# Second factor's rows moved by five transfers within SBUF, first factor selected at step 2, layer 2's weights one chunk later

## The chip, the cores and the metric

One core of a Trainium2 chip runs the whole program. The metric is device time in microseconds (us) of one execution. The kernel before takes 242.34 us, the median of three runs (242.28 to 242.69).

## The reference, cut to what matters

Each of 512 examples has 39 table rows of 16 numbers (the features, called X0 below). Two layers of products follow (a compressed interaction network), then three small dense layers.

```python
e = stack([tbl_f[ids[:, f]] for f in range(39)], axis=1)     # (512, 39, 16)
X0 = Xi = e
for W in (W0, W1):                                          # W0 (39*39, 128), W1 (39*128, 128)
    z = einsum('bmd,bnd->bdmn', X0, Xi).reshape(512, 16, 39 * Xi.shape[1])
    Xi = einsum('bdp,po->bod', z, W)                        # (512, 128, 16)
    res.append(Xi)
z = concatenate(res, axis=1).sum(-1)                        # (512, 256)
h = relu(concatenate([z, dense_ctx], 1) @ W_top1 + b_top1)  # 512 wide
h = relu(h @ W_top2 + b_top2)                               # 256 wide
y = h @ W_top3
```

## The kernel before

**Tiles, chunks, steps.** The 512 examples are four tiles of 128, each tile four chunks of 32 examples. A chunk is 32 examples by 16 dimensions, 512 columns. Layer 1 of a chunk takes seven steps (`PT`), 112 steps in all (`STEPS`). Step s belongs to chunk s // 7 and tile s // 28. In the text, chunk 0 is the first.

**A step.** The products of pairs of features stand on 128 partitions. For each partition, five features are chosen (`_factors`): two of them are the *factors* a and b, kept in SBUF (`factors`, a ring of three chunks), and three are the *selections*, which TensorE writes to two PSUM banks (`select`, line 914). In step u of a chunk VectorE multiplies factor a (u even) or b (u odd) by a selection (`multiply`, line 756). In step 6 a is squared. ScalarE rounds the product (line 555), VectorE takes the remainder (`rest_z`, line 766), and TensorE, five steps later (`LAG`), multiplies both with the weights in three matmuls (`layer1`, lines 934 to 936). In tile 0 three of seven steps are multiplied without rounding (line 929).

**The two factors before the change.** Both are selected by a TensorE matmul of a 0/1 matrix with the tile's features (`fill_factor`, line 901) into one PSUM bank (`turn_bank`), and copied by ScalarE to SBUF (`take_factor`, line 447). For chunk i + 1, b is filled at step 3 of chunk i (`FILL_B`) and a at step 4 (`FILL_A`). As both use the same bank, the second fill waits until ScalarE has copied the first. At a tile's first chunk the features come late, so that a is filled at step 24 or 25 of the tile before (`A_AT`) and b one step later (`B_AT`). Chunk 0's factors are filled ahead of step 0 into banks of their own, and this stays.

**Layer 2.** For each chunk, layer 1's sum is copied (`take_xi`), transposed on TensorE (`turn_xi`) and copied again (`take_xit`). `g_block` (line 961, steps 15 and 18 after the chunk's start) multiplies it with the features laid out in blocks (`diag`), and ScalarE copies the result (`take_g`, line 564). When a tile is complete, `layer2` (line 978) multiplies it with W1, from step 40 (tile 0), 68 and 96.

**Order.** Each engine has its list of work written out by hand, step by step, in loops over s, and engines wait on semaphores. So an instruction that waits holds up everything behind it on its engine. ScalarE in a step: round, embed, keep, line, take_g, take_xi, take_xit, take_factor, take_x. TensorE in a step: select, turn_x, turn_xi, g_block, layer2, fill_factor, layer1, and the fill of a tile's first chunk last. VectorE: multiply(s), rest_z(s - 2), and in places the splitting of the next tile's features (`rest_hi`, `rest_mid`), which waits for gathers.

**Transfers.** SyncE (SP) issues all transfers but the gathers. Its loop goes by chunks: at chunk i it waits until layer 1 of chunk i - 1 has begun, then at a tile's first chunk it writes the tile's features to DRAM and reads them back as `diag` in eight transfers (`spread_lines`), and at chunks 0, 1, 2 it loads a third of W1 each (`W1_PIECES`), at chunk 3 the weights of the dense layers. GpSimd (POOL) gathers table rows, one transfer a feature (line 368).

Of the kernel before, what the change touches and what calls it, by code (L numbers as in the profile page):

```python
# [23 lines left out]
F = 39  # L24
# [3 lines left out]
P = 128  # L28
TILES = B // P
# [49 lines left out]
HB = SB // 2  # L79
FILL_A = 4  # L80
FILL_B = 3
EMBED_AT = [8, SPT + 2]
# [4 lines left out]
A_AT = [0, 24, 25, 25]  # L87
B_AT = [0, 25, 26, 26]
S2_AT = SPT - PT + G_AT[-1] + 1
# [22 lines left out]
def chunk_at(s, offset):  # L112

    i, rest = divmod(s - offset, PT)
    return i if rest == 0 and 0 <= i < CHUNKS else None


def build(nc, ids, row_numbers, small_tables, tables, order, dense_t, w0_pair, w0_mirror, w1,
# [30 lines left out]
    with ctx:  # L149
# [6 lines left out]
        def sem(name):  # L156
            return ctx.enter_context(nc.semaphore(name))
# [127 lines left out]
        lined = sem("lined")  # L285
        line_out = [sem(f"line_out{j}") for j in range(TILES)]
        w0_summed = sem("w0_summed")
        w0_rounded = sem("w0_rounded")
# [32 lines left out]
        for s in range(STEPS):  # L321
            bt, v = divmod(s, SPT)
            if bt + 1 < TILES:
                for k, at in enumerate(X_AT[bt + 1]):
                    if v == at:
                        fills[0].append(("x", bt + 1, k))
            if (i := chunk_at(s, FILL_B)) is not None and (i + 1) % CPT:
                fills[0].append(("b", i + 1, 0))
            if (i := chunk_at(s, FILL_A)) is not None and (i + 1) % CPT:
                fills[0].append(("a", i + 1, 0))  # L330
            if bt + 1 < TILES and v == A_AT[bt + 1]:
                fills[0].append(("a", CPT * (bt + 1), 0))
            if bt + 1 < TILES and v == B_AT[bt + 1]:
                fills[0].append(("b", CPT * (bt + 1), 0))
        fill = {job: (k, n) for k, jobs in enumerate(fills) for n, job in enumerate(jobs)}

        def after(sems, *job):

            k, n = fill[job]
            return sems[k], n + 1  # L340

        def turn_bank_of(*job):

            return turn_banks[fill[job][0]]

        line_pieces = [sum(len(groups[b]) for b in range(t)) for t in range(TILES + 1)]

# [27 lines left out]
        def _(sp):  # L375
# [16 lines left out]
            def spread_lines(bt):  # L392
# [6 lines left out]
                for b in range(SB):  # L399
                    sp.dma_start(diag[b * D:(b + 1) * D, bt % 2, :, b % HB, :],  # L400
                                 lines[bt, b::SB].rearrange("r d m -> d r m")).then_inc(diag_in[bt % 2], 16)

            sp.wait_ge(zeroed, 4)
            sp.wait_ge(ones_set, 1)
            for i in range(CHUNKS):
                if i:
                    sp.wait_ge(l1_used, PT * (i - 1) + 1)
                if i % CPT == 0:
                    spread_lines(i // CPT)
                if i == CTX_CHUNK:  # L410
                    sp.wait_ge(ctx_zeroed, 1)
                    for lo in range(0, CTX_ROWS, 32):
                        sp.dma_start(ctx_whole[lo:lo + DC, 0, :], dense_t).then_inc(ctx_in, 16)
                        sp.dma_start(ctx_whole[lo:lo + DC, 1, :], wt1[2 * P:2 * P + DC, :]).then_inc(ctx_in, 16)
                if i < W1_PIECES:
                    if i == 0:
                        sp.wait_ge(looked_up, first_match[-1])
                    m = slice(i * F // W1_PIECES, (i + 1) * F // W1_PIECES)
                    sp.dma_start(w1_sb[:, m, :], w1.rearrange("(m n) o -> n m o", n=O)[:, m, :]).then_inc(w1_in, 16)
                if i == W1_PIECES:  # L420
                    sp.dma_start(wt1_sb[:], wt1[0:2 * P, :].rearrange("(k p) h -> p k h", p=P)).then_inc(mlp_in, 16)
                    sp.dma_start(wt2_sb[:], wt2.rearrange("(k p) h -> p k h", p=P)).then_inc(mlp_in, 16)
                    sp.dma_start(wt3_sb[:], wt3).then_inc(mlp_in, 16)
                    sp.dma_start(bt1_sb[:], bt1).then_inc(mlp_in, 16)
                    sp.dma_start(bt2_sb[:], bt2).then_inc(mlp_in, 16)
# [5 lines left out]
        def _(act):  # L431
# [8 lines left out]

            def take_factor(name, i):

                act.wait_ge(*after(turn_filled, name, i, 0))
                if i >= F_RING:
                    act.wait_ge(product, PT * (i - F_RING + 1))
                k = fill[name, i, 0][0]
                nc.scalar.activation(factors[:, i % F_RING, "ab".index(name), :], turn_banks[k],  # L447
                                     ACT.Copy).then_inc(turn_taken[k], 1)
# [95 lines left out]
            take_x(0, 0, signal=chunk0_taken)  # L544
            take_factor("a", 0)
            take_x(0, 0, first=CB)
# [43 lines left out]
            for s in range(LAST):  # L590
# [37 lines left out]
                if (i := chunk_at(s, TURN_XI)) is not None:  # L628
                    take_xit(i)
                if (i := chunk_at(s, FILL_B)) is not None and (i + 1) % CPT:  # L630
                    take_factor("b", i + 1)
                if (i := chunk_at(s, FILL_A)) is not None and (i + 1) % CPT:
                    take_factor("a", i + 1)
                if bt + 1 < TILES:
                    for k, at in enumerate(X_AT[bt + 1]):
                        if v == at:
                            take_x(bt + 1, k)
                    if v == A_AT[bt + 1]:
                        take_factor("a", CPT * (bt + 1))
                    if v == B_AT[bt + 1]:  # L640
                        take_factor("b", CPT * (bt + 1))
                if s >= MLP_AT and (s - MLP_AT) % 2 == 0 and (s - MLP_AT) // 2 < H1T + H2T:
# [12 lines left out]
        def _(dve):  # L655
# [79 lines left out]
            def multiply(s):  # L735
# [11 lines left out]
                k, j = u % 2, u // 2  # L747
                if u < 2:
                    dve.wait_ge(*after(turn_taken, "ab"[u], i, 0))
                one = factors[:, i % F_RING, k, :]  # L750
# [83 lines left out]
        def _(pe):  # L834
# [61 lines left out]
            def fill_factor(name, i):  # L896

                turn_free(name, i, 0)
                features_there(i)
                k = fill[name, i, 0][0]  # L900
                nc.tensor.matmul(turn_banks[k], sel[:, SELECTS + "ab".index(name), :], columns(i // CPT, i % CPT),  # L901
                                 start=True, stop=True).then_inc(turn_filled[k], 1)
# [175 lines left out]
            for s in range(LAST):  # L1078
# [14 lines left out]
                if 0 <= tile < TILES - 1 and k < S2_STEPS[tile]:  # L1093
                    layer2(tile, F * k // S2_STEPS[tile], F * (k + 1) // S2_STEPS[tile])
                if (i := chunk_at(s, FILL_B)) is not None and (i + 1) % CPT:
                    fill_factor("b", i + 1)
                if (i := chunk_at(s, FILL_A)) is not None and (i + 1) % CPT:
# [5 lines left out]
                if bt + 1 < TILES and v == A_AT[bt + 1]:  # L1103
                    fill_factor("a", CPT * (bt + 1))
                if bt + 1 < TILES and v == B_AT[bt + 1]:
                    fill_factor("b", CPT * (bt + 1))
                if s >= MLP_AT and (s - MLP_AT) % 2 == 0 and (s - MLP_AT) // 2 < H1T + H2T:
# [25 lines left out]
def _factors():  # L1133
# [31 lines left out]
    assert len(seen) + F == PAIRS and all(n < m for n, m in seen)  # L1165
    return factors, pairs, second


# [69 lines left out]
```

## Time and profile before

| | |
|---|---|
| median of three runs | 242.34 us (242.28 to 242.69) |
| the profiled execution | 242.69 us, of which the span of its instructions is 240.8 us |
| mean granted TensorE clock | 0.986 of full speed |
| TensorE busy | 216.6 us (90%) |
| VectorE busy | 179.7 us (75%) |
| ScalarE busy | 169.6 us (70%) |

A row of the timeline gives start, duration, engine, line, operation and operands. Brackets hold the idle time of the engine just before it and what ended that wait. TensorE's matmuls are pipelined: one may start before the one ahead of it has ended, so the cost of one more is read from the distance of starts. SPq are the issues of transfers by SyncE.

### The profile page before, as it was taken

The page shows a single profiled execution, that of the slowest core. Times are in us where ns is not written, and L with a number is a line of the kernel's source. Part 1 is how long each engine was busy: PE and PEld are TensorE (multiplying, and loading weights), DVE is VectorE, ACT ScalarE, POOL GpSimd, SP SyncE. Part 2 cuts the span into 40 slices and gives each one's busy share as a digit, 9 for nine tenths or more (in the row PEclk, how much of TensorE's full clock was granted, in tenths as well). Part 3 has the DMA queues.
Part 4 walks back from the last instruction along what each step waited for, and adds up shares of the span by engine and source line. Part 5 has one row for each costly group of instructions (what it writes and reads, how often), then busy time and mean ns, then how long its engine had stood idle before and what let it go on. Part 6 is the DMA issues. An engine that isn't in the chain of part 4 may idle for free.

```text
span 240.8 us, 4930 instructions
## 1 busy us (share of the span) xinstructions
PE 216.6 (90%) x1817; PEld 160.9 (67%) x1817; DVE 179.7 (75%) x304; ACT 169.6 (70%) x299; POOL 103.0 (43%) x102
## 2 busy tenths in 40 slices
PE   3779776869789987999999699999999999999996
PEld 3779753435445556776777377677767778778795
DVE  1688998997869899979687998969799686532010
ACT  4996864786868988697869888796867575385003
POOL 4778777677767777574666643000000000000000
PEclk9999899999999997999999999999999999999999
DMA  5961010279522400100240000003000000000000
GB/s 137 193 125 11 8 9 8 72 170 283 152 65 68 56 7 11 33 7 8 63 60 8 4 5 7 0 16 83 14 0 3 0 0 0 4 0 0 3 0 0
DMA packets 21743, 10.19 MB, mean 42 GB/s; under 512 B 11368, under 2 KB 20605, under 8 KB 21720
## 3 DMA queue, kind: packets, MB, share of 16 engines
q1 hardware_dynamic: 18584, 9.08, 16.2%
q0 software_dynamic: 3136, 0.81, 4.0%
q8 instruction: 14, 0.23, 0.4%
q14 instruction: 9, 0.07, 0.1%
HBM read 8.57 MB, written 1.31 MB: 41 GB/s over the span
## 4 chain that ended last, share of the span: by engine, by line
PE 66%; DVE 14%; ACT 9%; issue 7%; DMA 3%; DVEq 0%; ACTq 0%; POOLq 0%
PE s_bank L978 15%; PE g_bank L961 8%; PE l_bank L934 6%; PE l_bank L936 6%; PE l_bank L935 6%; DVE w_sb L692 4%; PE b_bank L914 3%; PE l_bank L929 3%; DVE z L756 3%; PE l_bank L942 2%; DVE z_lo L766 2%; DMA feat<-tbl,ids_sb 2%; PE turn_bank L901 2%; PE l_bank L932 1%; PE turn_bank L879 1%
## 5 line engine op out<-in xcount | busy, mean ns | idle before, releaser
L368 POOL DMA_INDIRECT feat<-tbl,ids_sb x98 | 102.8, 1049 | 43.8 <-PE l_bank L936 17.8
L555 ACT ACTIVATE z_hi<-z 128x512 fp32r<-128x512 f32 x100 | 61.5, 631 | 9.8 <-DVE z L756 6.3
L756 DVE TENSOR_TENSOR z<-factors,b_bank 128x512 f32<-128x512 f32 x84 | 57.3, 682 | 14.1 <-ACT factors L447 11.6
L766 DVE TENSOR_TENSOR z_lo<-z,z_hi 128x512 fp32r<-128x512 f32 x84 | 57.6, 686 | 2.8 <-ACT z_hi L555 2.7
L978 PE MATMUL s_bank<-g,w_sb 128*128 128x128 f32 x312 | 48.9, 284 | 2.6 <-ACT g L564 2.6
L978 PEld LDWEIGHTS s_bank<-g,w_sb 128*128 128x128 f32 x312 | 43.4, 194 | 8.6 <-issue 5.2
L934 PE MATMUL l_bank<-z_hi,w_hi 128*128 128x512 f32 x84 | 42.5, 506 | 0.0
L564 ACT ACTIVATE g<-g_bank 128x640 f32<-128x640 f32 x32 | 22.4, 701 | 18.8 <-PE g_bank L961 18.8
L936 PE MATMUL l_bank<-z_hi,w_lo 128*128 128x512 f32 x84 | 33.5, 399 | 0.0
L935 PE MATMUL l_bank<-z_lo,w_hi 128*128 128x512 f32 x84 | 33.3, 396 | 0.0
L961 PEld LDWEIGHTS g_bank<-diag,xit 64*128 64x128 f32 x256 | 18.3, 186 | 12.9 <-issue 11.3
L961 PE MATMUL g_bank<-diag,xit 64*128 64x160 f32 x256 | 26.1, 322 | 0.5 <-ACT g L564 0.4
L447 ACT ACTIVATE factors<-turn_bank 128x512 f32<-128x512 f32 x30 | 17.9, 595 | 6.5 <-PE turn_bank L901 5.0
L914 PE MATMUL b_bank<-xs,sel 117*128 117x512 bf16 x48 | 18.6, 388 | 1.4 <-DVE direct_z L756 0.8
L936 PEld LDWEIGHTS l_bank<-z_hi,w_lo 128*128 128x128 f32 x84 | 16.0, 190 | 3.6
L934 PEld LDWEIGHTS l_bank<-z_hi,w_hi 128*128 128x128 f32 x84 | 16.3, 194 | 3.0 <-issue 2.1
L935 PEld LDWEIGHTS l_bank<-z_lo,w_hi 128*128 128x128 f32 x84 | 16.3, 194 | 0.7
L901 PE MATMUL turn_bank<-xs,sel 117*128 117x512 bf16 x30 | 11.6, 387 | 4.9 <-ACT factors L447 4.9
L587 ACT ACTIVATE g<-b_bank,bt_sb 128x384 f32<-128x384 f32 (+1 forms) x8 | 3.7, 473 | 15.7 <-PE b_bank L1019 11.0
L914 PEld LDWEIGHTS b_bank<-xs,sel 117*128 117x128 bf16 x48 | 4.7, 98 | 13.4 <-issue 9.2
L929 PE MATMUL l_bank<-direct_z,w0p 128*128 128x512 f32 x24 | 12.6, 605 | 0.0
L766 DVE TENSOR_TENSOR z_hi<-z,z_hi 39x512 fp32r<-39x512 f32 x16 | 11.0, 690 | 0.5
(180 smaller groups left out, 316.9 us busy)
## 6 DMA issues: line engine op xcount, KB each, us to landing
w_sb<-w SPq DMA_DIRECT2D x3, 832.0 KB
feat<-tbl,ids_sb POOLq DMA_INDIRECT x98, 2.4
lines<-line SPq DMA_DIRECT2D x4, 320.0 KB, 2.2
diag<-lines SPq DMA_DIRECT2D x32, 40.0 KB, 2.2
wt_sb<-wt SPq DMA_DIRECT2D x2, 512.0 KB
g<-small SPq DMA_DIRECT2D x1, 770.0 KB
g<-small SPq DMA_DIRECT2D x1, 448.0 KB
w0p<-w_pair SPq DMA_DIRECT2D x1, 448.0 KB
```

Source lines behind the costliest of these rows:

```text
L368: nc.gpsimd.indirect_dma_start(feat[:, bt % 2, n * D:(n + 1) * D], None, tables[order[n]], bass.IndirectOffsetOnAxis(ids_sb[:, bt, order[n ...
L555: nc.scalar.activation(z_hi[:, s % RING, :], z[:, at, :], ACT.Copy).then_inc(rounded, 1)
L564: nc.scalar.activation(to.rearrange("p m (k q) -> p m k q", k=2), g_bank[:, :, 0:GS * HB * GW].rearrange("p k (q m) -> p m k q", m=GW), AC ...
L756: nc.vector.tensor_tensor(target, one, other, ALU.mult).then_inc(product, 1)
L766: nc.vector.tensor_sub(low[rows, s % RING, :], z[rows, SPLITS[s] % Z_RING, :], z_hi[rows, s % RING, :].bitcast(f32)).then_inc(remainder, 1)
L914: nc.tensor.matmul(b_bank[q % B_RING][:], sel[:, j, :], columns(*divmod(i, CPT)), start=True, stop=True).then_inc(selected, 1)
L929: nc.tensor.matmul(bank[:], w0p[:, t, :], direct_z[:, (s - SPLITS[s]) % WHOLE, :], start=u == 0, stop=False).then_inc(l1_used, 1)
L934: nc.tensor.matmul(bank[:], w0_hi[:, t, :], z_hi[:, t, :], start=u == 0, stop=False)
L935: nc.tensor.matmul(bank[:], w0_hi[:, t, :], z_lo[:, t, :], start=False, stop=False)
L936: nc.tensor.matmul(bank[:], w0_lo[:, t, :], z_hi[:, t, :], start=False, stop=False).then_inc(l1_used, 1)
L961: last = nc.tensor.matmul(g_banks[h][:, q * HB * GW:(q + 1) * HB * GW], xit[rows, i % 2, r * P:(r + 1) * P], diag[rows, bt % 2, c * SUBS + ...
L978: last = nc.tensor.matmul(s2_bank[:, 0:P], w1_sb[:, order[m], :], g[:, bt % 2, m, :], start=m == 0, stop=m == F - 1)
```

## The change

Factor b is no longer selected on TensorE and copied on ScalarE, but for chunk 0. The features of b's rows all stand among a's rows of the same chunk, shifted, and so b's 128 rows are copied from a's rows in SBUF by five transfers of 39, 25, 39, 14 and 11 rows of 2 KB (the last with every fourth row as source). SyncE issues them for chunk i + 1 at the head of chunk i, behind a wait for a's copy; VectorE's step 1 of a chunk waits for all five. Factor a is filled at step 2 in place of step 4; at tile boundaries at the same step as before. The loads of W1 move from SyncE's chunks 0, 1, 2 to 1, 2, 3, and the dense layers' weights from chunk 3 to 4.

```diff
-FILL_A = 4
-FILL_B = 3
+FILL_A = 2
-B_AT = [0, 25, 26, 26]
+        b_in = [sem(f"b_in{j}") for j in range(F_RING)]
-            if (i := chunk_at(s, FILL_B)) is not None and (i + 1) % CPT:
-                fills[0].append(("b", i + 1, 0))
-            if bt + 1 < TILES and v == B_AT[bt + 1]:
-                fills[0].append(("b", CPT * (bt + 1), 0))
+        b_pieces = _second_rows()
+            def spread_b(i):
+                sp.wait_ge(*after(turn_taken, "a", i, 0))
+                a, b = (factors[:, i % F_RING, k, :] for k in range(2))
+                for to, end, start, step in b_pieces:
+                    sp.dma_start(b[to:end, :], a[start:start + (end - to - 1) * step + 1:step, :]).then_inc(b_in[i % F_RING], 16)
             for i in range(CHUNKS):
                 if i:
                     sp.wait_ge(l1_used, PT * (i - 1) + 1)
+                if i + 1 < CHUNKS:
+                    spread_b(i + 1)
                 if i % CPT == 0:
                     spread_lines(i // CPT)
...
-                if i < W1_PIECES:
-                    if i == 0:
+                if 1 <= i <= W1_PIECES:
+                    if i == 1:
                         sp.wait_ge(looked_up, first_match[-1])
-                    m = slice(i * F // W1_PIECES, (i + 1) * F // W1_PIECES)
+                    m = slice((i - 1) * F // W1_PIECES, i * F // W1_PIECES)
                     sp.dma_start(w1_sb[:, m, :], w1.rearrange("(m n) o -> n m o", n=O)[:, m, :]).then_inc(w1_in, 16)
-                if i == W1_PIECES:
+                if i == W1_PIECES + 1:
                     sp.dma_start(wt1_sb[:], wt1[0:2 * P, :].rearrange("(k p) h -> p k h", p=P)).then_inc(mlp_in, 16)
...
-            def take_factor(name, i):
-                act.wait_ge(*after(turn_filled, name, i, 0))
+            def take_factor(i):
+                act.wait_ge(*after(turn_filled, "a", i, 0))
                 if i >= F_RING:
                     act.wait_ge(product, PT * (i - F_RING + 1))
+                if i > F_RING:
+                    act.wait_ge(b_in[i % F_RING], 16 * len(b_pieces) * (i // F_RING - (i % F_RING == 0)))
...
-                if u < 2:
-                    dve.wait_ge(*after(turn_taken, "ab"[u], i, 0))
+                if u == 0:
+                    dve.wait_ge(*after(turn_taken, "a", i, 0))
+                if u == 1 and i == 0:
+                    dve.wait_ge(*after(turn_taken, "b", 0, 0))
+                if u == 1 and i:
+                    dve.wait_ge(b_in[i % F_RING], 16 * len(b_pieces) * (i // F_RING + (i % F_RING > 0)))
...
-                if (i := chunk_at(s, FILL_B)) is not None and (i + 1) % CPT:
-                    fill_factor("b", i + 1)
-                if bt + 1 < TILES and v == B_AT[bt + 1]:
-                    fill_factor("b", CPT * (bt + 1))
+def _second_rows():
+    factors = _factors()[0]
+    starts = [0, F, REST_LO.start, REST_LO.stop, P - 1 - len(range(0, F, 4)), P]
+    pieces = []
+    for p, end in zip(starts, starts[1:]):
+        source, step = int(factors[SELECTS + 1, p]), 1 if end < P else 4
+        for k in range(end - p):
+            assert factors[SELECTS + 1, p + k] in (factors[SELECTS, source + k * step], -1)
+        pieces.append((p, end, source, step))
+    return pieces
```

The calls of `take_factor("b", ...)` in ScalarE's loop go with them.

## Rows read from the trace of the kernel before

**Rows 1.** Busy time of each engine by stretch; PEclk is the granted clock.
```profile
40.00:56.00 16.00, 12.30 (x49) 6.33 (x47) 15.38 (x25) 12.90 (x24) 11.43 (x12) 1.00 0.55 126
75.00:92.00 17.00, 15.08 (x79) 8.64 (x77) 16.16 (x27) 15.11 (x28) 13.04 (x14) 1.00 0.27 46
92.00:116.00 24.00, 23.33 (x148) 17.68 (x148) 20.84 (x36) 18.56 (x35) 14.99 (x16) 0.93 0.10 14
161.00:202.00 41.00, 40.98 (x269) 31.03 (x267) 35.31 (x59) 27.90 (x50) 0.00 (x0) 1.00 0.08 17
```

A row of this view has the stretch, its length, the busy time (and number of instructions) of PE, PEld, DVE, ACT and POOL, the granted clock, the share of the transfer engines' time, and GB/s.

**Rows 2.** TensorE's timeline: step 45, ahead of which a fill stands, and step 47.
```profile
100.84 0.61 PE L978 MATMUL s_bank<-g,w_sb 128*128 128x128 f32 x4
101.73 0.40 PE L935 MATMUL l_bank<-z_lo,w_hi 128*128 128x512 f32 x1
...
104.04 0.61 PE L978 MATMUL s_bank<-g,w_sb 128*128 128x128 f32 x4
104.72 0.39 PE L935 MATMUL l_bank<-z_lo,w_hi 128*128 128x512 f32 x1
```

**Rows 3.** SyncE's issues from 43 us on, and two landing times: `diag`, `ids_sb`.
```profile
43.90 0.35 SPq L395 DMA_DIRECT2D lines<-line  x1
46.12 3.79 SPq L400 DMA_DIRECT2D diag<-lines  x8
...
DMA to landing us min/median/max: 1.9/2.2/3.4
...
DMA to landing us min/median/max: 2.0/2.0/2.0
```

**Rows 4.** Tile 0: ScalarE's line copies, and VectorE's first product with b1.
```profile
42.97 0.82 ACT L456 ACTIVATE line<-feat 128x240 f32<-128x240 f32 x2
...
47.17 0.68 DVE L756 TENSOR_TENSOR direct_z<-factors,b_bank 128x512 f32<-128x512 f32 x1
```

**Rows 5.** Tile 0: VectorE's waits for gathers, and the gathers' landing times.
```profile
56.72 0.28 DVE L667 TENSOR_TENSOR rest<-feat 128x112 f32<-128x112 f32 x1 [1.28 <-DMA feat<-tbl,ids_sb]
63.48 0.26 DVE L667 TENSOR_TENSOR rest<-feat 128x96 f32<-128x96 f32 x1 [1.18 <-DMA feat<-tbl,ids_sb]
...
DMA to landing us min/median/max: 2.3/2.4/6.4
```

**Rows 6.** Chunk 4: copy of a, product with b (75.04), chunk 5's first (83.33).
```profile
72.16 0.60 ACT L447 ACTIVATE factors<-turn_bank 128x512 f32<-128x512 f32 x1 [0.89 <-PE turn_bank L901]
...
75.04 0.69 DVE L756 TENSOR_TENSOR z<-factors,b_bank 128x512 f32<-128x512 f32 x1 [0.45 <-ACT factors L447]
...
83.33 0.69 DVE L756 TENSOR_TENSOR z<-factors,b_bank 128x512 f32<-128x512 f32 x1 [0.64 <-ACT factors L447]
```

**Rows 7.** Steps 39 and 40: product, copy of g, TensorE's wait for it.
```profile
89.52 0.68 DVE L756 TENSOR_TENSOR z<-factors,b_bank 128x512 f32<-128x512 f32 x1
...
91.46 0.69 ACT L564 ACTIVATE g<-g_bank 128x640 f32<-128x640 f32 x1
...
92.29 0.46 PE L978 MATMUL s_bank<-g,w_sb 128*128 128x128 f32 x2 [1.22 <-ACT g L564]
```

**Rows 8.** Chunk 8: copy of a, product with b, VectorE's later waits, TensorE's third selection.
```profile
116.07 0.59 ACT L447 ACTIVATE factors<-turn_bank 128x512 f32<-128x512 f32 x1
...
118.07 0.68 DVE L756 TENSOR_TENSOR z<-factors,b_bank 128x512 f32<-128x512 f32 x1
...
122.32 0.69 DVE L756 TENSOR_TENSOR z<-factors,b_bank 128x512 f32<-128x512 f32 x1 [0.33 <-PE b_bank L914]
...
127.39 0.69 DVE L756 TENSOR_TENSOR z<-factors,b_bank 128x512 f32<-128x512 f32 x1 [1.33 <-ACT factors L447]
...
129.77 0.68 DVE L793 TENSOR_TENSOR dt_sb<-ctx_whole,dt_sb 32x512 fp32r<-32x512 f32 x1 [0.49 <-ACT wt1c_sb L596]
...
121.79 0.39 PE L914 MATMUL b_bank<-xs,sel 117*128 117x512 bf16 x1
```

**Rows 9.** TensorE's wait at step 68, the first matmul of tile 1's layer 2.
```profile
138.23 0.49 PE L978 MATMUL s_bank<-g,w_sb 128*128 128x128 f32 x2 [1.34 <-ACT g L564]
```

More of the change, by code:

```diff
@@ L439, in take_x @@
                     ACT.Copy).then_inc(signal or turn_taken[fill["x", bt, k][0]], 1)
-            def take_factor(name, i):
-                act.wait_ge(*after(turn_filled, name, i, 0))
+            def take_factor(i):
+                act.wait_ge(*after(turn_filled, "a", i, 0))
                 if i >= F_RING:
                     act.wait_ge(product, PT * (i - F_RING + 1))
-                k = fill[name, i, 0][0]
-                nc.scalar.activation(factors[:, i % F_RING, "ab".index(name), :], turn_banks[k],
+                if i > F_RING:
+                    act.wait_ge(b_in[i % F_RING], 16 * len(b_pieces) * (i // F_RING - (i % F_RING == 0)))
+                k = fill["a", i, 0][0]
+                nc.scalar.activation(factors[:, i % F_RING, 0, :], turn_banks[k],
                                      ACT.Copy).then_inc(turn_taken[k], 1)
@@ L544, in _ @@
             take_x(0, 0, signal=chunk0_taken)
-            take_factor("a", 0)
+            take_factor(0)
             take_x(0, 0, first=CB)
@@ L629, in _ @@
                     take_xit(i)
-                if (i := chunk_at(s, FILL_B)) is not None and (i + 1) % CPT:
-                    take_factor("b", i + 1)
                 if (i := chunk_at(s, FILL_A)) is not None and (i + 1) % CPT:
-                    take_factor("a", i + 1)
+                    take_factor(i + 1)
                 if bt + 1 < TILES:
@@ L638, in _ @@
                     if v == A_AT[bt + 1]:
-                        take_factor("a", CPT * (bt + 1))
-                    if v == B_AT[bt + 1]:
-                        take_factor("b", CPT * (bt + 1))
+                        take_factor(CPT * (bt + 1))
                 if s >= MLP_AT and (s - MLP_AT) % 2 == 0 and (s - MLP_AT) // 2 < H1T + H2T:
@@ L1094, in _ @@
                     layer2(tile, F * k // S2_STEPS[tile], F * (k + 1) // S2_STEPS[tile])
-                if (i := chunk_at(s, FILL_B)) is not None and (i + 1) % CPT:
-                    fill_factor("b", i + 1)
                 if (i := chunk_at(s, FILL_A)) is not None and (i + 1) % CPT:
```

## The prediction, made blind

> **What bounds the kernel now.** I read the busy time by stretch first [rows 1]. From 161 to 202 us TensorE is busy 40.98 of 41.00 us: whatever it no longer does there comes off the time. From 40 to 56 and from 75 to 92 us VectorE is the fuller one (15.38 of 16.00, 16.16 of 17.00) and TensorE has gaps. So I read TensorE's timeline next, for what ends its gaps. The two that matter stand where layer 2 of a tile begins: at 92.29 (step 40) it has waited 1.22 us for ScalarE's copy of g [rows 7], at 138.23 (step 68) 1.34 us for the same [rows 9]. Step 40's copy waits its turn on ScalarE behind the rounding of step 39's product, which VectorE begins at 89.52. So the kernel has two ties, steps 40 and 68, at which TensorE is set by VectorE; behind 138 us TensorE alone sets the end. What TensorE saves ahead of a tie only lengthens its wait, and VectorE being late ahead of a tie costs.
>
> **What goes.** Fifteen fills of b on TensorE and fifteen copies on ScalarE (0.6 us each, as a's copies [rows 6, 8]). A fill's price on a full TensorE is read from the distance of starts: from layer 2's four matmuls to the second matmul of layer 1 it is 101.73 - 100.84 = 0.89 us with a fill between, 104.72 - 104.04 = 0.68 us without [rows 2], so 0.21 us. ScalarE's copies cost nothing where TensorE or VectorE sets the end, which is nearly everywhere, so I count them at nothing; their worth is that a's copy, now two steps earlier, no longer holds up VectorE's first product of a chunk (0.64 us at 83.33 [rows 6], 1.33 us at 127.39 [rows 8]).
>
> **What comes.** b now lands later than a's copy by the wake of SyncE's queue, four further issues, and the last landing. Wake: the line copies end at 42.97 + 0.82 = 43.79, the issue behind them starts at 43.90: 0.1 us [rows 3, 4]. Issues: eight in 3.79 us, 0.47 us each, so the fifth starts 1.9 us after the first [rows 3]. Landing: 1.9 to 3.4 us, median 2.2, for `diag`, whose pieces are 160 bytes; 2.0 us for `ids_sb`, a straight load [rows 3]. No row has a transfer from SBUF to SBUF; rows of 2 KB are nearer to the straight load, and I take 2.0. So b is there 4.0 us after a's copy has ended; the bounds are 3.9 and 5.4. The next two steps use it.
>
> Here a rule speaks against the change. The Trainium skill, "DMA: Bandwidth & Descriptors", section "Rules for kernel authors", holds that transfers to disjoint parts of the partitions are not worth splitting since they serialize, and that small ones should be made one. Were the five to run one behind the other, b would come after 0.1 + 5 x 2.0 = 10 us. The eight `diag` transfers speak against it: started 0.47 us apart, none of the 32 took over 3.4 us from issue to landing, where eight in a row would take the last one 8 x 2.2 - 3.4 = 14 us. I keep 4.0 and carry the other as a rival.
>
> **Stretch by stretch.** *Tile 0, to 72 us.* a1 is copied between the two line copies, at about 43.4 to 44.0, so b1 lands at 48.0; VectorE wants it at 47.17 [rows 4] and is full there [rows 1]: +0.8 us. In return W1's thirds come later. Now they are issued right behind the `diag` transfers, which end at 49.91, while the gathers for tile 1 are under way, and these land up to 6.4 us after their issue where 2.4 is usual; VectorE waits 1.28 and 1.18 us for them [rows 5]. After the change the first third is issued behind b2, at about 55, and only the last few gathers can meet it. I take both waits as gone: 0.8 - 1.28 - 1.18 = -1.7 us at the end of tile 0. If neither went, it would be +0.8.
>
> *To the tie at step 40.* a4 is copied at step 24 as before; it ends at 72.76 - 1.7 = 71.1, b4 lands at 75.1, as late as it is used now (75.04) [rows 6]. The wait of 0.64 us for chunk 5's a goes, and so step 39's product, the copy of g and layer 2 come 0.6 us earlier, at 91.7. TensorE gets there sooner still, and waits.
>
> *To the tie at step 68.* One fill (b7) goes ahead of chunk 8: -0.2. a8's copy ends at 116.66, b8 lands at 120.7, used at 118.07 [rows 8]: VectorE falls 2.6 us behind. Behind this wait stand on VectorE all products and remainders, and on ScalarE, which rounds product 57, the copies of g, layer 1's sums and a9. TensorE first asks for product 57 in its third selection of the chunk, at 121.79 - 0.2 = 121.6; 120.7 + 0.7 = 121.4 is just in time. VectorE regains what it now waits, 0.33, 1.33 and 0.49 us [rows 8], together 2.15; 0.45 us are left at 130 us. From there to 138 us it is full, so the copy of g for step 68 comes 0.4 late. Together at 138.23: -0.6 - 0.2 + 0.4 = -0.4 us. The fills b8 to b10 only lengthen TensorE's wait.
>
> *To the end.* Five fills go (b11 to b15), 5 x 0.21 = 1.05 us. b12 at the third boundary is as late as b8, with the same margin on TensorE, and no tie shows behind it. SyncE's order: ahead of `spread_lines` it now waits for a's copy of step 2 and issues five transfers. From there to the last landing of `diag` it takes 2.3 (five issues) + 2.2 (the lines) + 3.8 (eight issues) + 3.4 (the longest landing) = 11.7 us [rows 3]; TensorE wants `diag` at step 15, 13 steps on, and ten steps take 138.23 - 121.79 = 16.4 us [rows 8, 9], so 21 us. Covered by some 9 us; what is over, if it is not, is paid once a tile. The dense layers' weights come at chunk 4 and are wanted at step 64; covered.
>
> Sum: -0.4 - 1.05 = -1.45, say -1.5 us. The profiled execution took 242.69 us, of which 240.8 is its span and 1.9 lies around it; that makes 241.2. It stands 0.35 over the median of its three runs, 242.34, so that a median of 240.9 follows; I say 241.0.
>
> **Rivals.** *(A) b comes too late at the tile boundaries; slower.* It decides at a lag of 4.2 us: from there TensorE's third selection of chunks 8 and 12 waits. At the upper bound, 5.4, chunk 4's b costs 1.4 more at step 40's tie, chunk 8's 1.4 more at step 68's, and chunk 12's 1.2 on TensorE: -1.5 + 4.0 = +2.5 us, 244.8. The gathers still meeting W1 does the same at step 40: 2.46 us back, 243.4. For it speaks that no row shows this kind of transfer, and that five on one queue are waited for together; against it, that the nearest row has 2.0. (B) *The ties open.* If VectorE, rid of its waits for a, gets ahead of TensorE at both ties, the waits of 1.22 and 1.34 us go too, and all fifteen fills count: 2.56 + 3.15 = 5.7 us, 236.6. Against it speaks that it is full ahead of step 40 [rows 1] and made late by b ahead of step 68. (C) *A second stretch at half clock.* From 92 to 116 us the granted clock is 0.93 on the mean [rows 1]: one stretch at 1.2 GHz in place of 2.4, right after TensorE's waits ahead of step 40. It costs 0.07 x 24 = 1.7 us. The change makes the wait at step 68 longer and whole; if the clock falls there as well, the gain is paid back: 242.5, no difference. (D) *The five serialize.* Then b comes 6 us later in each of 15 chunks, of which TensorE's lead (some 3 us at its selections, 121.79 against the product's end at 118.75 [rows 8]) hides half: 15 x 3 = +45 us, 287.
>
> **How the numbers follow.** Chances: forecast 0.45 (239.8 to 241.8), A 0.23, B 0.13, C 0.17, D 0.02. No change means within 0.2%, 0.5 us, about what a measurement of this kernel can tell: 241.86 to 242.82. Faster: forecast and B, 0.58. Same: C, 0.17. Slower: A and D, 0.25. The range takes in the forecast, C, the nearer half of A (to 243.7) and the nearer half of B (from 238.3); about 0.2 is left out.
>
> **What would show it.** In the changed profile: no fill of b behind chunk 0; the fifth issue 1.9 us after the first, and VectorE's first product with b of chunks 4, 8 and 12 waiting for a transfer, about 4.0 us after the end of a's copy; no such wait worth naming in the other chunks but 1; VectorE's waits for gathers in tile 0 gone; TensorE's waits for the copy of g at steps 40 and 68 still there, longer than now, the first ending near 91.7; none of them behind. Wrong would be a landing over 2.2 us, selections of chunks 8 and 12 that wait, a TensorE without waits at both ties, or a second stretch at half clock.

## The result, and the profile after

The changed kernel takes **259.44 us** (median of 12 runs, 257.74 to 261.51), the kernel before 243.05 (12 runs beside it, 241.90 to 246.12). The ratio is 1.0675, with a 95% interval of 1.0631 to 1.0718: slower by 16.4 us. The forecast was 241.0, with a range of 238.3 to 243.7. Both were missed. The profiled execution of the changed kernel took 257.74 us, its span is 255.9. Ratios, and the medians of the runs below, leave out executions in the slow state, those over 1.5% longer than the fastest of the same kernel.

I read the busy time by stretch first, as before [rows 1].

```profile
40.00:56.00 16.00, 12.02 (x35) 5.24 (x33) 12.68 (x21) 9.41 (x18) 9.10 (x10) 0.82 0.27 57
75.00:95.00 20.00, 17.25 (x87) 9.95 (x87) 14.51 (x24) 13.16 (x25) 14.82 (x15) 1.00 0.39 97
95.00:120.00 25.00, 20.54 (x126) 15.40 (x124) 22.12 (x39) 18.18 (x33) 15.73 (x14) 0.93 0.38 87
145.00:170.00 25.00, 20.52 (x117) 15.49 (x117) 21.33 (x39) 17.55 (x33) 6.28 (x7) 0.86 0.13 27
```

VectorE, which was full from 40 to 56 us (15.38 of 16.00) and from 75 to 92 [rows 1], is now busy 12.68 of 16.00 and 14.51 of 20.00 us. No engine has taken its place, so something is waited for. TensorE's granted clock is below 1.00 in three of these stretches: 0.82 from 40 to 56, where it was 1.00, 0.93 from 95 to 120, as it was from 92 to 116 before [rows 1], and 0.86 from 145 to 170.

The waits of the changed kernel say for what (engine, line, releaser; total us, times, longest):

```profile
ACT z_hi L562 <- DVE z L763: 37.4, 36, 4.2
DVE z L763 <- DMA factors<-factors: 18.0, 9, 4.1
PE s_bank L985 <- ACT g L571: 7.9, 3, 3.7
DVE direct_z L763 <- issue: 4.6, 2, 2.9
```

VectorE waits 18.0 us for the transfers of b in nine chunks. The last row, 4.6 us in chunks 1 and 2, is the same wait, with no releaser named. ScalarE, which rounds the products, waits behind VectorE, and TensorE waits 7.9 us for the copies of g at the beginnings of layer 2.

The timeline shows where. Line 404 is the issue of b's transfers, 454 a's copy, 763 the products, 921 the selections, 985 layer 2.

```profile
45.43 4.03 SPq L404 DMA_DIRECT2D factors<-factors  x5
...
51.40 0.69 DVE L763 TENSOR_TENSOR direct_z<-factors,b_bank 128x512 f32<-128x512 f32 x1 [2.94 <-issue]
...
52.14 0.39 PE L921 MATMUL b_bank<-xs,sel 117*128 117x512 bf16 x1 [3.43 <-DVE direct_z L763]
...
75.60 0.60 ACT L454 ACTIVATE factors<-turn_bank 128x512 f32<-128x512 f32 x1 [0.89 <-PE turn_bank L908]
...
76.27 3.94 SPq L404 DMA_DIRECT2D factors<-factors  x5
...
81.87 0.69 DVE L763 TENSOR_TENSOR z<-factors,b_bank 128x512 f32<-128x512 f32 x1 [3.82 <-DMA factors<-factors]
...
99.87 0.46 PE L985 MATMUL s_bank<-g,w_sb 128*128 128x128 f32 x2 [3.53 <-ACT g L571]
...
123.99 0.59 ACT L454 ACTIVATE factors<-turn_bank 128x512 f32<-128x512 f32 x1
...
124.67 3.96 SPq L404 DMA_DIRECT2D factors<-factors  x5
...
130.13 0.69 DVE L763 TENSOR_TENSOR z<-factors,b_bank 128x512 f32<-128x512 f32 x1 [4.05 <-DMA factors<-factors]
...
130.88 0.39 PE L921 MATMUL b_bank<-xs,sel 117*128 117x512 bf16 x1 [1.23 <-DVE z L763]
...
149.49 0.79 PE L985 MATMUL s_bank<-g,w_sb 128*128 128x128 f32 x2 [3.68 <-ACT g L571]
...
180.83 0.39 PE L921 MATMUL b_bank<-xs,sel 117*128 117x512 bf16 x1 [1.13 <-DVE z L763]
```

**The lag of b.** In chunk 4, a's copy ends at 75.60 + 0.60 = 76.20, the first issue starts 0.07 later, the five issues take 3.94 us, and the product with b starts at 81.87. That is a lag of 5.67 us, where 4.0 was forecast and 5.4 was the upper bound. Chunk 8: 130.13 - (123.99 + 0.59) = 5.55. The eight `diag` transfers took 3.79 us together [rows 3]. Here five take longer than those eight.

**The ties.** Layer 2 of tile 0 begins at 99.87 where it was 92.29 [rows 7], that of tile 1 at 149.49 where it was 138.23 [rows 9]: 7.58 and 11.26 us later. The span is 15.1 us longer (255.9 - 240.8). The third selections of chunks 8 and 12 wait 1.23 and 1.13 us; that of chunk 8 had no wait before (121.79 in [rows 8]).

### The profile page after: what moved, and what is told of

The parts are those of the page before. It is cut to its first block, busy times and chain, and to the rows that moved or that the text cites. A ratio compares the mean times of both kernels' runs of the same rounds, so it can differ in the third digit from the quotient of the medians.

```text
span 255.9 us, 4951 instructions
## 1 busy us (share of the span) xinstructions
PE 221.7 (87%) x1802; PEld 163.4 (64%) x1802; DVE 179.6 (70%) x304; ACT 162.7 (64%) x284; POOL 104.5 (41%) x102
## 4 chain that ended last, share of the span: by engine, by line
PE 57%; DVE 13%; ACT 8%; issue 7%; DMA 7%; SPq 6%; DVEq 0%; POOL 0%; ACTq 0%
PE s_bank L985 13%; SPq L404 6%; PE g_bank L968 6%; PE l_bank L941 5%; PE l_bank L943 5%; PE l_bank L942 5%; DMA factors<-factors 5%; DVE w_sb L695 4%; PE b_bank L921 3%; DVE z L763 2%; PE l_bank L936 2%; PE l_bank L949 2%; PE l_bank L939 2%; ACT g L571 1%; PE turn_bank L886 1%
## 5 line engine op out<-in xcount | busy, mean ns | idle before, releaser
L364 POOL DMA_INDIRECT feat<-tbl,ids_sb x98 | 104.2, 1064 | 55.9 <-PE l_bank L943 30.8
L985 PE MATMUL s_bank<-g,w_sb 128*128 128x128 f32 x312 | 49.8, 288 | 7.9 <-ACT g L571 7.9
L985 PEld LDWEIGHTS s_bank<-g,w_sb 128*128 128x128 f32 x312 | 44.3, 197 | 13.9 <-issue 7.5
L943 PE MATMUL l_bank<-z_hi,w_lo 128*128 128x512 f32 x84 | 34.1, 406 | 0.0
L942 PE MATMUL l_bank<-z_lo,w_hi 128*128 128x512 f32 x84 | 34.0, 405 | 0.0
L921 PE MATMUL b_bank<-xs,sel 117*128 117x512 bf16 x48 | 19.4, 404 | 8.5 <-DVE z L763 4.3
L942 PEld LDWEIGHTS l_bank<-z_lo,w_hi 128*128 128x128 f32 x84 | 16.6, 198 | 0.8
L949 PE MATMUL l_bank<-id,xi 128*128 128x128 f32 x64 | 10.8, 296 | 3.4 <-ACT xi L579 3.2
L936 PE MATMUL l_bank<-direct_z,w0p 128*128 128x512 f32 x24 | 13.5, 644 | 0.0
L949 PEld LDWEIGHTS l_bank<-id,xi 128*128 128x128 f32 x64 | 8.2, 151 | 7.6 <-ACT xi L579 6.0
L763 DVE TENSOR_TENSOR direct_z<-factors,b_bank 128x512 f32<-128x512 f32 x12 | 8.2, 685 | 6.2 <-issue 4.6
```

The lines of the kernel that those rows point to most:

```text
L364: nc.gpsimd.indirect_dma_start(feat[:, bt % 2, n * D:(n + 1) * D], None, tables[order[n]], bass.IndirectOffsetOnAxis(ids_sb[:, bt, order[n ...
L763: nc.vector.tensor_tensor(target, one, other, ALU.mult).then_inc(product, 1)
L921: nc.tensor.matmul(b_bank[q % B_RING][:], sel[:, j, :], columns(*divmod(i, CPT)), start=True, stop=True).then_inc(selected, 1)
L942: nc.tensor.matmul(bank[:], w0_hi[:, t, :], z_lo[:, t, :], start=False, stop=False)
L943: nc.tensor.matmul(bank[:], w0_lo[:, t, :], z_hi[:, t, :], start=False, stop=False).then_inc(l1_used, 1)
L949: last = nc.tensor.transpose(l1_bank[i % 2][:, r * P:(r + 1) * P], xi[:, r * P:(r + 1) * P], id32[:])
```

## The experiments

**Three theories.** Lag: b is late because issues are dear, and the rest follows from that lateness. W1: the loads moved on SyncE's queue are what costs. Clock: it is TensorE's clock that falls behind the longer waits. A further question was whether tile boundaries alone pay, as the forecast's rival A had it.

**e1_w1_later: the moved loads alone, on the kernel before.**

```diff
-                if i < W1_PIECES:
-                    if i == 0:
+                if 1 <= i <= W1_PIECES:
+                    if i == 1:
...
-                if i == W1_PIECES:
+                if i == W1_PIECES + 1:
```

> The kernel before with the third part of the change alone: W1's loads at SyncE's chunks 1, 2, 3 and the dense layers' weights at 4. My forecast put 2.46 us of VectorE's waits for gathers in tile 0 on W1's traffic. Theory of the forecast: both waits vanish, the tie at step 40 comes 1 to 2 us earlier, and 0.5 to 2 us come off the end. Rival: the gathers are late by themselves or the tie takes it all back: within 0.5 us of before.

Measured: 241.42 us, ratio 0.9944 (0.9905 to 0.9984). The loads' move is a gain. VectorE's two waits of [rows 5] are gone, and its products, which ran 1.43 us later than before up to the first of these, run 0.77 us earlier past the second: 2.2 us of the forecast's 2.46. What is left of it at step 40 is 0.37 us, where 1 to 2 were expected, and the rest of the 2.0 us by which this profile's span is shorter comes behind:

```profile
92.00:116.00 24.00, 23.62 (x160) 17.83 (x161) 21.50 (x38) 20.28 (x38) 16.72 (x16) 1.00 0.10 17
...
91.92 0.46 PE L978 MATMUL s_bank<-g,w_sb 128*128 128x128 f32 x2 [1.21 <-ACT g L564]
```

The granted clock is 1.00 here, 0.93 before [rows 1], though TensorE's wait ahead of it (1.21 us) is as long as before (1.22 [rows 7]). That is not the loads' doing: m1_issue below, which is the kernel before up to 192 us, has 1.00 too, behind a wait of 1.21 us at 92.96:

```profile
92.00:116.00 24.00, 22.67 (x151) 16.94 (x152) 21.50 (x39) 20.27 (x38) 16.85 (x16) 1.00 0.09 15
```

So this low stretch is there in one execution of the same work and not in another, and the loads' move is better read against m1_issue: layer 2 begins 1.0 us earlier at step 40 (91.92 against 92.96) and 1.1 at step 68 (136.24 against 137.31). With the low stretch the kernel before took 45.94 us from tie to tie (138.23 - 92.29), m1_issue without it 44.35 (137.31 - 92.96): the stretch cost some 1.6 us.

**e2_w1_back: the changed kernel with the loads where they were.**

```diff
-                if 1 <= i <= W1_PIECES:
-                    if i == 1:
+                if i < W1_PIECES:
+                    if i == 0:
...
-                if i == W1_PIECES + 1:
+                if i == W1_PIECES:
```

> The changed kernel with W1's loads back at SyncE's chunks 0, 1, 2. Theory L (b's lag of 5.5 us makes the loss): within 2 us of the changed kernel, as W1 does not touch the lag of most chunks. Rival W (W1's traffic in b's way makes a good part of the loss): 4 us or more faster than the changed kernel.

Measured: 256.54 us, ratio 1.0562 (1.0483 to 1.0641). Most of the loss is there without the moved loads, so they are not its cause. By the medians this kernel is 2.9 us faster than the changed one, between what theory L and rival W expected, but there are three executions, the intervals of the two ratios touch, and the profiled execution (259.67) is the longer one: whether the move costs something here is not shown. In the lags it goes both ways: what chunk 6 gains (in the changed kernel its b stands behind the dense layers' weights on SyncE and is there 8.7 us after a; here at most 7.0), chunk 2 loses (5.5 becomes 7.7).

**e3_three and e4_one: the changed kernel with fewer of the five transfers from chunk 3 on.**

```diff
-        b_pieces = _second_rows()
+        def b_pieces(i):
+            return _second_rows()[:5 if i < F_RING else 3]
```

e4_one has 1 in place of 3. Both leave out rows of b, so that their results are not the reference's.

> The changed kernel with only the first three of the five transfers from chunk 3 on; the last 25 rows of b are then left as they were two rings before, so the products with them are not the right ones. b lands two issues (1.6 us) sooner, 3.9 us after a's copy, which is the lag of my forecast. Theory L, that the issue time is the term that was mis-sized and the rest of the sum holds: the boundaries of chunks 8 and 12 wait no longer on TensorE, VectorE's wait there falls from 4.0 to about 2.4 us, and the time falls by 6 us or more, to 248 to 253 with the lag of chunks 1 and 2 as it is. Rival C (the stretches at half clock make the loss on their own): within 3 us of the changed kernel.

> The changed kernel with only the first of the five transfers from chunk 3 on (the other 89 rows of b stay as they were two rings before, so the products with them are not the right ones). b lands 2.3 us after a's copy, less than the 4.0 of my forecast. Theory L: third point of a line, 5.5 us of lag gave 259.4, 3.9 gave 249.7; the waits at chunks 8 and 12 reach TensorE no longer, nor do the ties move: 243 to 246, what is left being chunks 1 and 2 (five transfers still) and a stretch at half clock. Rival C (the clock, not the lag): as with three transfers, 248 to 250.

Measured: three transfers 249.71 us, ratio 1.0291 (1.0229 to 1.0354); one 243.95, ratio 1.0054 (1.0023 to 1.0085). Chunk 8 with three (issues, product, and the tie at step 40):

```profile
96.47 0.46 PE L990 MATMUL s_bank<-g,w_sb 128*128 128x128 f32 x2 [2.96 <-ACT g L576]
...
120.73 2.74 SPq L409 DMA_DIRECT2D factors<-factors  x3
...
125.31 0.69 DVE L768 TENSOR_TENSOR z<-factors,b_bank 128x512 f32<-128x512 f32 x1 [3.19 <-DMA factors<-factors]
```

and with one:

```profile
121.57 0.69 DVE L768 TENSOR_TENSOR z<-factors,b_bank 128x512 f32<-128x512 f32 x1 [1.19 <-DMA factors<-factors]
```

Each transfer less brings b nearer to a, and the time follows. At chunks 4, 8 and 12 the lag is 5.67, 5.55 and 5.44 us with five; 4.35, 4.67 and 4.14 with three; 2.79, 2.68 and 2.59 with one. The point from which a boundary's selections wait was put at a lag of 4.2 us. With three, TensorE's third selection waits 0.38 us at chunk 8 (4.67) and not at chunk 12 (4.14); with one at neither: that point was placed rightly. But with three the lag is near the forecast's 4.0, and the time is 8 us over its 241. So the lag at these three chunks does not make the miss alone. Chunks 1 and 2 have all five in both kernels, and there both already lose: products run 2.9 and 2.7 us later at the end of tile 0. And in e3_three TensorE's clock is 0.93, 0.94 and 0.92 in the stretches from 95 to 120, 120 to 145 and 145 to 170.

**m1_issue: the price of an issue, measured by itself.** Behind all other work of the kernel before, SyncE issues groups of transfers and waits for each group.

```diff
+            measure(0, *[(new[k:k + 39], old[k + 5:k + 44]) for k in (0, 39, 78)])
+            measure(1, *[(new[k:k + 32], old[k + 32:k + 64]) for k in (0, 32, 64)])
+            measure(2, (new[:], old[:]))
+            measure(3, *[(new[k:k + 39], far[k + 5:k + 44]) for k in (0, 39, 78)])
+            measure(4, *[(new[k:k + 32], far[k + 32:k + 64]) for k in (0, 32, 64)])
+            measure(5, (new[:], far[:]))
+            measure(6, (new[39:64], old[14:39]), (new[103:117], old[0:14]), (new[117:128], old[3:44:4]))
+            measure(7, *[(new[k:k + 16], old[k + 32:k + 48]) for k in (0, 16, 32)])
```

`old` and `new` lie in SBUF, `far` in DRAM.

> The kernel before, with transfers added at SyncE's end, when it waits for nothing but the output: rows of 2 KB in groups, each group waited for: three of 39 rows within SBUF, three of 32 rows within SBUF, one of 128 within SBUF, three of 39 and of 32 from DRAM, one of 128 from DRAM, the other three of b's shapes, three of 16 rows. Theory N (a number of rows that is no multiple of 16 makes the issue dear): 39 rows cost some 0.75 us from either source, 32 rows 0.45. Theory S (an SBUF source makes it dear): 0.75 with SBUF as source for 39, 32 and 128 rows alike, 0.45 from DRAM. Landing is expected at 2.0 to 2.3 us behind the last issue in all groups.

Duration of an issue, in ns (minimum, median, maximum):

```profile
L429 SPq DMA_DIRECT2D feat<-feat x13: 527/594/918, 192.5 to 216.0; - x13
L429 SPq DMA_DIRECT2D feat<-lines x7: 312/362/418, 202.7 to 208.4; - x7
```

An issue with its source in SBUF takes 0.53 to 0.92 us, with its source in DRAM 0.31 to 0.42. Taken one by one, within SBUF: 39 rows 0.74 and 0.76 (the very first 0.92), 25, 14 and 11 rows 0.78, 0.82 and 0.75; but 16, 32 and 128 rows 0.53 to 0.59. From DRAM 39 rows (0.33 to 0.37) cost no more than 32 (0.31 to 0.42). So the place of the source counts. Within SBUF the shape counts too, but the groups of 39, 25, 14 and 11 rows differ from those of 16 and 32 also in the partitions at which they begin and by which they shift, so that it is not shown that the number of rows does it; theory N, which had 39 rows dear from either source, falls. The landing is not what differs: 1.8 to 2.6 us, median 1.9, where the trace tells it, and 2.0 to 2.3 were expected. The five of this change are of the dearest kind. The changed kernel's own 75 issues agree:

```profile
L404 SPq DMA_DIRECT2D factors<-factors x75: 687/757/888, 45.4 to 207.2; - x75
```

**e5_warm: twelve matmuls without use ahead of layer 2 at steps 40 and 68 of the changed kernel,** so that TensorE works where it waited.

```diff
+                if 0 <= tile < 2 and k == 0:
+                    pe.wait_ge(*after(turn_taken, "a", CPT * (tile + 1) + 2, 0))
+                    for _ in range(12):
+                        nc.tensor.matmul(turn_bank[:], sel[:, 0, :], sel[:, 0:4, :].rearrange("p q c -> p (q c)"),
+                                         start=True, stop=True)
```

> The changed kernel with twelve matmuls added ahead of layer 2's first one at steps 40 and 68, into the factors' PSUM bank, which is free there: they fill some 2.6 us of TensorE's two waits of 3.5 and 3.7 us for the copy of g, behind which the clock fell to half for 3.4 and 6.8 us. Theory C: these stretches go, and with them (3.4 + 6.8) x 0.5 = 5.1 us at most; 254 to 257. Theory L alone: a tie that waits gives back what the clock takes, within 1.5 us of the changed kernel.

Measured: 254.56 us, ratio 1.0451 (1.0377 to 1.0525), 4.9 us less than the changed kernel by the medians; the spans of the two profiled executions differ by 3.2 us (255.9 and 252.7).

```profile
95.00:120.00 25.00, 20.94 (x134) 14.44 (x130) 21.31 (x39) 17.25 (x33) 14.16 (x14) 1.00 0.34 85
145.00:170.00 25.00, 23.77 (x156) 16.87 (x155) 23.48 (x42) 20.00 (x37) 7.70 (x7) 1.00 0.12 27
...
95.94 2.76 PE L1103 MATMUL turn_bank<-sel 117*128 117x512 bf16 x12
...
99.66 0.46 PE L985 MATMUL s_bank<-g,w_sb 128*128 128x128 f32 x2 [0.96 <-ACT g L571]
...
148.97 0.49 PE L985 MATMUL s_bank<-g,w_sb 128*128 128x128 f32 x2 [0.85 <-ACT g L571]
```

The clock is whole where it was 0.93 and 0.86, while layer 2 begins as late as in the changed kernel (99.66 and 148.97 against 99.87 and 149.49). The share of these two low stretches is thus 3 to 5 us, in the profile almost all of it behind the second tie; the 11 us that are left are not theirs. The stretch from 40 to 56 us has 0.82 in both kernels, and what it costs was not tried.

**e8_inner and e11_bounds: which chunks pay.** On e1_w1_later, b by transfers (and a at step 2) for a list of chunks only.

```diff
+MOVED = (2, 3, 5, 6, 7, 9, 10, 11, 13, 14, 15)
...
+                if i + 1 in MOVED:
+                    spread_b(i + 1)
```

e11_bounds has (1, 4, 8, 12).

> The changed kernel with b of chunks 1, 4, 8 and 12 selected by matmul as before; the other eleven chunks' b by transfers, with the same lag of 5.5 us. Theory P (the place of the loss is chunk 1 and the first chunk of a tile, where a's copy leaves the least time): 239 to 245. Rival Q (the lag is paid in every chunk alike, 11 of 15): 252 to 255.

> The other half: transfers for b of chunks 1, 4, 8 and 12 alone, all others by matmul at steps 3 and 4 as before, W1 one chunk later. Theory P: nearly the whole loss, 252 to 258. Rival Q: 4 of 15 of it, 245 to 248.

Measured: inner chunks 249.87 us, ratio 1.0262 (1.0185 to 1.0339); chunk 1 and the tile boundaries 253.76, ratio 1.0406 (1.0305 to 1.0506). By the medians the four chunks of the second list cost more than the eleven of the first, though the intervals touch. Theory P holds for them, but its other half, that inner chunks go free, falls, and so does rival Q in both runs:

```profile
DVE z L774 <- DMA factors<-factors: 11.7, 6, 3.3
```

These are VectorE's waits for b in e8_inner: 11.7 us in six inner chunks, the longest 3.3. Against e1_w1_later the two lists cost 3.2% and 4.6% of the old time, 7.8% together; the changed kernel, with both, stands 7.3% over it. So they about add. Not all of the inner chunks' loss is the waits themselves: in e8_inner's profile TensorE's clock is 0.89 from 95 to 120 us and 0.93 in each of the two stretches of 25 us behind. Ahead of these the wait for b5 has already made layer 2 of tile 0 late, 94.66 against 91.92 in e1_w1_later.

**e6_early: on e1_w1_later, both factors still by matmul, but at steps 1 and 2.**

```diff
-FILL_A = 4
-FILL_B = 3
+FILL_A = 2
+FILL_B = 1
```

> The kernel with W1 one chunk later, and both factors selected on TensorE as before, but two steps earlier: b at step 1, a at step 2. This is the second part of the change without its transfers. Theory of the forecast: VectorE's waits for a go (0.64 us ahead of step 40, 1.33 ahead of step 68), and as both ties are set by VectorE, 1 to 2 us come off: 0.984 to 0.992 of before. Rival: ScalarE's copies stand in the way of the ties in either order, and nothing moves: 0.994 as with W1 alone.

Measured: 240.88 us, ratio 0.9914 (0.9878 to 0.9950). VectorE's waits for a ahead of both ties are gone, but layer 2 hardly comes sooner for it: at 91.87 and 136.02, against 91.92 and 136.24 in e1_w1_later.

```profile
136.02 0.80 PE L978 MATMUL s_bank<-g,w_sb 128*128 128x128 f32 x2 [2.10 <-ACT g L564]
```

Step 39's product runs 0.35 us earlier than in e1_w1_later (88.80 against 89.15), but ScalarE, which here still copies both factors, has no gap from 86.36 us to its copy of g at 91.00: it sets that tie, not VectorE, and the prediction had counted its copies at nothing. TensorE's wait at step 68 is 2.10 us now and the clock falls behind it, so that the profile's span is only 0.5 us shorter than before. The ratio's interval takes in both the theory and the rival.

**e7_late: on e1_w1_later, transfers only for chunks 11, 13, 14 and 15,** behind the last tie (`MOVED = (11, 13, 14, 15)`, the code of e8_inner).

> The kernel with W1 one chunk later, and the transfers used only for b of chunks 11, 13, 14 and 15, which lie behind the last tie and not at a tile's start (their a at step 2); all other factors as before. Theory of the forecast: TensorE is full there, four fills go, 4 x 0.21 = 0.84 us off what W1 alone gives: 0.991 of before. Rival: b's lag of 5.5 us reaches TensorE here too, or the fills were hidden: 0.994 or more.

Measured: 240.55 us, ratio 0.9913 (0.9880 to 0.9947). They do no harm there that the times show, though VectorE waits up to 2.3 us for them: TensorE sets the end there. Whether they gain cannot be told, as the interval overlaps that of e1_w1_later.

**e9_all and e10_early_warm: what remains, put together.** e10 is e6_early with six matmuls without use ahead of layer 2 at steps 40 and 68 (as in e5_warm); e9 is that and the four transfers of e7_late.

```diff
+FILL_A = 2
+FILL_B = 1
+MOVED = (11, 13, 14, 15)
...
+                    for _ in range(6):
+                        nc.tensor.matmul(turn_bank[:], sel[:, 0, :], sel[:, 0:4, :].rearrange("p q c -> p (q c)"),
+                                         start=True, stop=True)
```

> What gained, together: W1 one chunk later, both factors two steps earlier (steps 1 and 2), transfers for b of chunks 11, 13, 14 and 15 alone, and six matmuls ahead of layer 2's first one at steps 40 and 68, which fill 1.3 us of waits of 1.7 and 2.1 us behind which the clock fell for 3.4 us. If the parts add: 0.991 as with early factors, less 0.8 us for four fills and 1.7 us for the stretch at half clock: 0.981. Rival: the transfers of chunk 11 disturb tile 3's gathers, as in the kernel with late transfers alone, or the added matmuls are in the way: 0.990.

> The same without transfers: W1 one chunk later, both factors two steps earlier, six matmuls ahead of layer 2's first one at steps 40 and 68. Theory: the stretch at half clock behind step 68 goes, 1.7 us under the kernel with early factors: 0.984 of before. Rival: the added matmuls do not reach the clock, 0.991.

Measured: e9_all **238.77 us**, ratio 0.9824 (0.9760 to 0.9887), the fastest median of all and faster than both kernels; e10_early_warm 239.58, ratio 0.9870 (0.9807 to 0.9932), which takes in its theory and its rival. In e9_all TensorE hardly waits at either tie:

```profile
92.00:116.00 24.00, 23.61 (x162) 17.75 (x160) 21.03 (x37) 19.63 (x37) 19.12 (x17) 1.00 0.13 28
116.00:140.00 24.00, 23.21 (x146) 16.78 (x145) 21.91 (x38) 19.62 (x35) 16.31 (x17) 1.00 0.15 20
...
90.95 0.46 PE L996 MATMUL s_bank<-g,w_sb 128*128 128x128 f32 x2 [0.38 <-ACT g L582]
...
135.08 0.49 PE L996 MATMUL s_bank<-g,w_sb 128*128 128x128 f32 x2 [0.79 <-ACT g L582]
```

The two differ by 0.8 us, which is four fills at the 0.21 us of [rows 2]; their intervals overlap, so that this is not settled.

## Why the prediction was wrong

**The step that failed first is the lag of b, and in it the term of the issues.** It took 0.47 us an issue from `diag` [rows 3], 1.9 us from the first to the fifth. They took some 0.8 us each, 3.2 us from first to fifth. The landing, counted from the fifth issue to the product that waits, was taken at 2.0 and was 2.4 at chunk 4 (fifth issue at 79.47), 2.2 to 2.3 in most other chunks in which VectorE waited, and 2.6 to 3.2 in chunks 1, 5 and 7. The wake, 0.1, was right. So 0.07 + 3.2 + 2.4 = 5.67 in place of 4.0. The mistake in method: `diag` is read from DRAM, and its price of an issue was carried over to a source in SBUF without widening that term. The bounds of 3.9 and 5.4 came from the landing alone; the issue stood in both ends at one value.

**Tile 0** was to end 1.7 us early. At step 21 VectorE is 3.45 us late, 1.26 of which are there before the first transfer. They are not b's doing: the granted clock from 36 to 43 us was 1.00 in the kernel before and is 0.55 in the changed one, but also 0.53 in m1_issue, which is the kernel before up to 192 us and whose first products are 0.99 us late; e2_w1_back, with b by transfers, has 1.00 and no such lateness. The rows of the first three, in this order:

```profile
36.00:43.00 7.00, 5.06 (x40) 2.24 (x40) 6.10 (x15) 3.11 (x6) 5.17 (x7) 1.00 0.07 7
36.00:43.00 7.00, 6.07 (x38) 2.49 (x36) 5.13 (x13) 2.55 (x4) 5.27 (x6) 0.55 0.09 8
36.00:43.00 7.00, 6.07 (x35) 2.53 (x36) 5.19 (x13) 2.55 (x4) 5.17 (x7) 0.53 0.07 7
```

b1 was put at +0.8 and the products run 3.0 us later behind it. Its lag was 6.07 us, and TensorE's next selection waited 3.43. The gathers' waits went, as forecast; but of their 2.46 us only 0.8 are left at step 21, since VectorE now waits 1.65 us for b2, where it was to wait for nothing worth naming. It waits 1.54 for b3 too, but has that back by step 24, where it had waited 1.75 us for TensorE before. That other chunks than 1, 4, 8 and 12 go free was the second step that failed, and e8_inner shows its weight.

**The tie at step 40** was forecast at 91.7 and came at 99.87, 8.2 us off. The way of working was sound: before, b was used 75.04 - (72.16 + 0.60) = 2.28 us after a's copy [rows 6], so a lag of 5.67 makes VectorE 3.39 us later, and it was 3.38. Chunk 5 gains 0.7 by the earlier a, as forecast (0.6), and loses 1.6 by its own b, which was to go free.

**The tie at step 68** was to move 0.2 us later against step 40's and moved 3.68. b8 puts VectorE back by 3.5 us (2.6 forecast), of which it was to regain 2.15 in its old waits [rows 8]. By chunk 9's first product it has regained 1.86, but then it waits 1.43 us at the product with b9, which was to go free. (The profile names ScalarE's rounding there; the last rows of b9 came within 0.1 us of it, so that either alone would have held the product.) Rival A named this place, and its point of decision holds (e3_three).

**To the end** a gain of 1.05 us was forecast for five fills, and 3.88 us were lost from 149.49 on. Between the second tie and the end, e5_warm's profile is 2.7 us shorter than the changed kernel's: that is the clock behind the second tie, rival C's mechanism, forecast with a chance of its own and not together with A. The third selection of chunk 12 waits 1.13 us. What the fills gave does not show under these.

The three misses, 8.2 + 3.5 + 4.9, are the 16.6 us between a shift of -1.5 forecast and one of +15.1 measured. **Rival A was the mechanism, but its price of 244.8 was far too low.** It let only the boundaries pay, took b1 and the clock at the forecast's values, and gave 5.4 us of lag a cost of 4.0 us. The runs show how the time goes with the lag: 244.0 us at some 2.7, 249.7 at some 4.4, 259.4 at some 5.5, with the low stretches of the clock, and the five transfers for chunks 1 and 2, in all three.

**What held:** the two ties, and that TensorE's waits there grow; the gathers freed by the later W1 (e1_w1_later); that the earlier a ends VectorE's waits for it (e6_early), though not that the ties come earlier by it; `diag` covered, as no wait for it shows; and that the five do not run one behind the other (rival D).

The Trainium skill's rule that was weighed ("DMA: Bandwidth & Descriptors", section "Rules for kernel authors") has two halves here. That such transfers serialize is not what the trace shows: in most chunks the last landed 2.2 to 2.4 us after its issue, with four ahead of it. That small transfers should be made one fits the issues measured, but was not run in this kernel: e4_one's single transfer, some 2.7 us behind a, carries 39 of b's 128 rows, and m1_issue's one of 128 rows took 0.53 us to issue and 2.34 from its issue to the next, which waits for it.

**What stays open.** The old kernel's clock fell behind a wait of 1.22 us in one execution and, in m1_issue, not behind 1.21; why is not known. Why an issue from SBUF is dear, and whether the number of rows or their place makes 39 dearer than 32, was not tried. How the loss divides between chunk 1 and the boundaries was not tried either.

## What to carry to other kernels

Before a copy is given to the transfer queues, work out its lag as wake + issues x price of one issue + landing, with the price taken from a transfer with the same source and shape, and the same doubt on it as on the landing. Then hold this lag against the distance from producer to first use at every place where it is used, inner chunks too, and move only those copies whose distance is larger, or whose reader has time to wait; here these were the chunks behind the last tie, where VectorE waited up to 2.3 us and TensorE set the end. A wait that grows on TensorE can cost twice, once by itself and once by the clock behind it; here a few matmuls without use in the gap showed which part is which, and gave 3 to 5 us back. And before a low clock or a late start is put down to a change, look for it in a second execution of the old kernel.

## What the runs showed of the hardware

- An issue by SyncE took 0.31 to 0.42 us for a source in DRAM and 0.53 to 0.92 within SBUF; within SBUF 16, 32 and 128 rows took 0.53 to 0.59, and 39, 25, 14 and 11 rows, which begin at other partitions, 0.74 to 0.82 (0.92 the very first).
- Five small transfers, issued one after another, kept their queue for 3.94 us, longer than the last of them took to land. The Trainium skill ("DMA: Bandwidth & Descriptors", section "Issuing engines are not separate DMA queues") holds that the sequencer's time to start a transfer is usually small beside the transfer itself; here it is 0.7 to 0.8 us for one transfer against the 2.2 to 2.4 that the last took, about a third, and the measurement decides.
- TensorE's granted clock was 0.93 and 0.86 on the mean behind waits of 3.53 and 3.68 us, and 1.00 at both places when matmuls filled the gap; this was worth 3 to 5 us.
- The same program can have a low stretch in one execution and none in another: 0.93 and 1.00 from 92 to 116 us in the kernel before and in m1_issue, behind waits of 1.22 and 1.21 us.
